# Four buffers for split halves, the first butterfly mix behind other slabs, and one row buffer for two biases

## What was changed

There are four buffers for the halves instead of three. ScalarE and VectorE split three parts of the next slab, instead of two, ahead of the work on a slab's result. The quarters of the first mix stand behind slabs 4, 6 and 7 (and a last one at the end) instead of behind slabs 3, 5 and 7; ScalarE's copies of them follow. The second bias row no longer has a buffer of its own: it is loaded into bcs after the first has been added.

```diff
@@ -56,7 +56,7 @@
 FEATS = 7 * KD + 2 * NT + 2 * H1
 PARTS = 4
 PART = SLAB // PARTS
-NSPLIT = 3
+NSPLIT = 4
 STREAM = GNN_SLABS + EXP_SLABS + CON_SLABS
 
 
@@ -173,12 +173,11 @@
             *mixes("_1c"),
             ("probs_by_source", [T, HEADS, T], F32))
 
-        *_, B0, B1, U, bias2 = phase(
+        *_, B0, B1, U = phase(
             *mixes("_2"),
             ("B0", [P, NT, T], F32),
             ("B1", [P, NT, T], F32),
-            ("U", [P, HID], F32),
-            ("bias2", [T, D], F32))
+            ("U", [P, HID], F32))
         V, by_node = phase(
             ("V", [P, HID], F32),
             ("by_node", [P, 2, NT * GRP], F32))
@@ -323,13 +322,14 @@
                 if i == 10:
                     sp.wait_ge(biased, 1)
                     sp.dma_start(bcs[:], A["rows"][1:2, :].broadcast_to([T, D])).then_inc(bias_in, 16)
-                    sp.dma_start(bias2[:], A["rows"][2:3, :].broadcast_to([T, D])).then_inc(bias_in, 16)
                 if i == 20:
                     sp.wait_ge(composed, 1)
                     coef(2)
                 if i == 24:
                     sp.wait_ge(composed, 2)
                     coef(3)
+                    sp.wait_ge(con_biased, 1)
+                    sp.dma_start(bcs[:], A["rows"][2:3, :].broadcast_to([T, D])).then_inc(bias_in, 16)
 
             sp.wait_ge(lo_ready, split_no(STREAM - SLOTS, PARTS - 1) + 1)
             sp.dma_start(ring[:, 0, 0:2048], A["w_down"]).then_inc(down_in, 16)
@@ -385,11 +385,10 @@
                 grow(nc.gpsimd, 3, s).then_inc(dn_high_grown, 1)
                 if s < STAGES - 1:
                     pool.wait_ge(dn_high_grown, s)
-            pool.wait_ge(bias_in, 32)
             pool.wait_ge(centered, 4)
-            nc.gpsimd.tensor_tensor(x[:], x[:], bcs[:], ALU.add).then_inc(pool_step, 1)
-            pool.wait_ge(pool_step, 4)
-            nc.gpsimd.tensor_tensor(x[:], x[:], bias2[:], ALU.add).then_inc(con_biased, 1)
+            for n in range(2):
+                pool.wait_ge(bias_in, 16 * (n + 1))
+                nc.gpsimd.tensor_tensor(x[:], x[:], bcs[:], ALU.add).then_inc(con_biased, 1)
             root(3)
             pool.wait_ge(ms_ready, 1)
             nc.gpsimd.tensor_tensor(rms[:], ms[:], minus_half[:], ALU.pow).then_inc(rms_ready, 1)
@@ -469,9 +468,9 @@
 
             for n in range(EXP_SLABS):
                 split_until(GNN_SLABS + n, PARTS)
-                if n >= 4 and n % 2 == 0:
-                    evac_up1((n - 4) // 2)
-                split_until(GNN_SLABS + n + 1, 2)
+                if n >= 5 and n % 2:
+                    evac_up1((n - 5) // 2)
+                split_until(GNN_SLABS + n + 1, 3)
                 act.wait_ge(part_used, PARTS * (GNN_SLABS + n + 1))
                 if n >= 2:
                     act.wait_ge(exp_turned, n - 1)
@@ -716,8 +715,9 @@
                 expand(n)
                 if n >= 1:
                     exp_turn(n - 1)
-                if n >= 3 and n % 2:
-                    up1((n - 3) // 2)
+                if n >= 4 and n % 2 == 0:
+                    up1((n - 4) // 2)
+            up1(2)
             exp_turn(7)
             up1(3)
 
@@ -1155,7 +1155,7 @@
                     ins.then_inc(composed, 1)
 
             for n in range(EXP_SLABS):
-                sub_until(GNN_SLABS + min(n + 2, EXP_SLABS), 2)
+                sub_until(GNN_SLABS + min(n + 2, EXP_SLABS), 3)
                 dve.wait_ge(exp_turned, n + 1)
                 nc.vector.tensor_tensor(B1[:, 4 * n:4 * n + 4, :],
                                         bank[4 + n % 2][:, 0:4 * T].rearrange("p (k t) -> p k t", t=T),
@@ -1235,7 +1235,7 @@
             for n in range(2):
                 cols = slice(n * BANK, (n + 1) * BANK)
                 if n == 0:
-                    dve.wait_ge(con_biased, 1)
+                    dve.wait_ge(con_biased, 2)
                     dve.wait_ge(con_half, 1)
                 else:
                     dve.wait_ge(part_used, PARTS * STREAM)
```

## The computation

```python
x = x + gnn0(layernorm(x))                     # dense attention, 7 weights of 1024 x 1024
h = layernorm(x) @ W_exp + b_exp               # 96 x 4096
h = butterfly(h, up_weights)                   # 12 stages of 2 x 2 mixes
h = gelu(h + up_bias)
h = butterfly(h, down_weights)                 # 12 stages
x = x + h @ W_con + b_con + down_bias          # 96 x 1024
x = x + gnn1(layernorm(x))                     # edge attention over 1,632 + 96 edges
x = x + layernorm(x) @ weight.T + pooled(layernorm(x)) @ disha
```

## The kernel as it stood

| what | value |
|---|---|
| median of 3 executions | 340.39 us (339.78 to 340.49) |
| profiled execution | 341.07 us, span 339.3 us |
| TensorE matmuls busy | 314.7 us, 93% of the span |
| VectorE busy | 253.7 us, 75% |
| ScalarE busy | 146.3 us, 43% |
| VectorE subtractions, L982 | 91 of 1247 ns on average |
| ScalarE roundings, L428 | 91 of 1048 ns on average |
| DMA, mean over the span | 247 GB/s |

### Its profile

The page is one execution under the profiler, slowest core; times in us unless marked ns, Lnnn a source line. Parts: engine busy times, 40 slices in busy tenths (PEclk is TensorE's granted clock), DMA queues, the critical chain, the costliest instruction groups (busy, mean ns, idle before and its releaser), DMA issues.

```text
span 339.3 us, 4633 instructions
## 1 busy us (share of the span) xinstructions
PE 314.7 (93%) x1938; PEld 213.8 (63%) x1938; DVE 253.7 (75%) x338; ACT 146.3 (43%) x166; POOL 26.3 (8%) x26
## 2 busy tenths in 40 slices
PE   7899998999998989859997899999999999999996
PEld 6335434485845566537665698877776676878553
DVE  4445899958896888993779977778888887745683
ACT  1232003434362627752876428667666706320031
POOL 2340000000000000000000069000000002000000
PEclk9999999999999999996999699999999999999999
DMA  8999999998747688878876910248888883300001
GB/s 297 395 400 430 414 430 401 421 348 286 282 156 277 247 311 290 309 300 333 277 274 239 398 52 2 76 104 311 334 317 267 320 282 91 161 0 0 2 0 46
DMA packets 8196, 83.84 MB, mean 247 GB/s; under 512 B 1136, under 2 KB 1776, under 8 KB 3184
## 3 DMA queue, kind: packets, MB, share of 16 engines
q1 hardware_dynamic: 7424, 80.48, 62.9%
q10 hardware_dynamic: 608, 1.37, 1.7%
q0 software_dynamic: 144, 1.70, 1.2%
HBM read 83.15 MB, written 0.39 MB: 246 GB/s over the span
## 4 chain that ended last, share of the span: by engine, by line
PE 67%; DVE 15%; ACT 6%; DMA 5%; issue 5%; POOL 1%; DVEq 0%; POOLq 0%
PE bank L556 11%; PE bank L558 10%; PE bank L557 9%; PE bank L560 8%; PE bank L702 6%; DMA ends<-in_ends 4%; DVE part_lo L982 4%; DVE ends L1043 3%; PE bank L726 3%; PE bank L895 3%; ACT part_hi L428 3%; PE bank L567 3%; PE bank L790 2%; ACT U L275 2%; PE bank L869 2%
## 5 line engine op out<-in xcount | busy, mean ns | idle before, releaser
L982 DVE TENSOR_TENSOR part_lo<-ring,part_hi 128x1024 fp32r<-128x1024 f32 x91 | 111.9, 1247 | 38.3 <-ACT part_hi L428 36.7
L428 ACT CAST part_hi<-ring 128x1024 fp32r<-128x1024 f32 x91 | 94.4, 1048 | 96.1 <-PE bank L558 71.2
L556 PE MATMUL bank<-part_hi,xT_hi 128*96 128x512 f32 x96 | 41.2, 429 | 8.0 <-DVE part_lo L982 6.3
L558 PE MATMUL bank<-part_hi,xT_lo 128*96 128x512 f32 x96 | 38.3, 399 | 0.0
L557 PE MATMUL bank<-part_lo,xT_hi 128*96 128x512 f32 x96 | 38.2, 398 | 0.0
L560 PE MATMUL bank<-ring,fm 128*96 128x512 f32 x84 | 37.8, 592 | 0.0
L560 PE MATMUL bank<-ring,xT 128*96 128x512 f32 x64 | 28.5, 593 | 2.2 <-DMA ring<-in_stream 2.2
L556 PEld LDWEIGHTS bank<-part_hi,xT_hi 128*96 128x96 f32 x96 | 15.8, 164 | 18.0 <-DVE part_lo L982 7.4
L560 PEld LDWEIGHTS bank<-ring,fm 128*96 128x96 f32 x84 | 13.4, 163 | 17.9 <-issue 17.0
L567 PE MATMUL bank<-ident 128*128 128x128 f32 x160 | 21.3, 293 | 1.6 <-POOL ident L357 1.6
L567 PEld LDWEIGHTS bank<-ident 128*128 128x128 f32 x160 | 20.6, 207 | 3.2 <-POOL ident L357 1.6
(11 more groups left out here) (187 smaller groups left out, 458.9 us busy)
## 6 DMA issues: line engine op xcount, KB each, us to landing
ring<-in_stream SPq DMA_DIRECT2D x32, 2048.0 KB, 8.5
early<-in_coef SPq DMA_DIRECT2D x4, 992.0 KB, 8.8
ends<-in_ends POOLq DMA_DIRECT2D x1, 1664.0 KB, 14.2
by_node<-in_ends ACTq DMA_DIRECT2D x1, 1248.0 KB, 7.3
up_low<-in_coef SPq DMA_DIRECT2D x1, 1024.0 KB, 13.6
up_high<-in_coef SPq DMA_DIRECT2D x1, 1024.0 KB, 12.7
dn_low<-in_coef SPq DMA_DIRECT2D x1, 1024.0 KB, 9.0
dn_high<-in_coef SPq DMA_DIRECT2D x1, 1024.0 KB, 8.5
```

What stands on the lines that cost most here:

```text
L428: nc.scalar.copy(part_hi[:, n % NSPLIT, :], ring[:, slot_of(i), c * PART:(c + 1) * PART]).then_inc(hi_ready, 1)
L556: nc.tensor.matmul(b, lhs[1][:, tile, :], hi[:, cols], start=start, stop=False)
L558: mm = nc.tensor.matmul(b, lhs[2][:, tile, :], hi[:, cols], start=False, stop=stop)
L982: nc.vector.tensor_tensor(part_lo[:, n % NSPLIT, :], ring[:, slot_of(i), c * PART:(c + 1) * PART], part_hi[:, n % NSPLIT, :].bitcast(F32), ...
```

## Measured

Run time went down by 3.3%.

The kernel went from 340.44 us to 328.59 us, a ratio of 0.9667 (95% interval 0.9627 to 0.9707). The profiled execution took 328.65 us, with a span of 326.9 us. Lines of the program moved by one: the slab's matmuls are now L555 to L557, the mix is L701, the roundings L427; the subtractions are still L982.

What follows compares the result with a forecast made beforehand. The prediction took TensorE to bound the stretch from about 126 to 196 us, held up by waits. It summed 340.4 - 5.7 - 3 = 331.7 us, held a little back for VectorE to give 332.0, range 329 to 336.5.

Steps and rivals of the forecast that it cites:

- TensorE bounds this stretch: Between about 126 and 196 us, TensorE sets the time, but is held up by waits for up_low and part_lo.
- an engine with room: VectorE, busy 21.53 of 27 us in the expansion, can take the work that hides the composition behind other slabs.
- The wait for up_low and the low clock: At the first mix, the 2.9 us wait and the half-speed mix (1.3) and slab matmuls (1.5) go: 5.7 us.
- I take 3 of the 5.4 us: Six TensorE waits for part_lo total 5.4 us; the third part split ahead should save 3 us of them.
- The low clock from 186 to 196 us stays: Mixes behind the last slab keep their order, so the low clock there remains; no gain counted.
- The other stages should gain little: Outside the stretch from 126 to 196 us, TensorE is nearly full, so little gain is expected.
- The bias rows lay off the path: Loading the second bias row later costs nothing, as coefficients and slabs wait for ring room there anyway.
- The strongest way to slower: One more 1.23 us subtraction before each slab's VectorE bias add, seven times: 8.6 us against 5.7 gained, 343.3 us; slower 0.04.

## Afterwards

### Why the prediction was right in direction and short in size

The forecast was 332.0 us, from 329 to 336.5; 328.59 us were measured. The main cause is that the loop from TensorE through ScalarE and VectorE back to TensorE was too tight in the expansion, and the change loosened it at two places that need each other. With the fourth buffer taken back out of the changed kernel, and all else left, it took 336.59 us instead of 328.59: 8.0 us. With only the order of the mix taken back it took 335.65 us: 7.1 us. The order alone, on three buffers, gained 3.4 us, and buffers and lookahead alone 4.0 us. Each half is worth about twice as much beside the other as alone, so the shares don't add up to 11.85.

The first place is the buffer. With three buffers a rounding waits until TensorE has used the part three before. In the slab at 138 us of the kernel before, 2.83 us pass from the end of a subtraction until the one three parts later can start: TensorE works on the part for 1.64 us, to the end of its last matmul, ScalarE rounds for 1.05 us, and the rest is handing over. VectorE has two more subtractions to do meanwhile, 2.28 us, so it stood still for 0.55 us. In the changed kernel these waits are gone; with the fourth buffer taken back out they return (0.53 us, four times).

The second place is the order, and it made the longest wait, 5.76 us. TensorE waited 2.9 us for VectorE to compose up_low and then ran the mix and the first matmuls of the next slab at the low clock; ScalarE's rounding waited for that slab's first part, and VectorE for the rounding. With buffers and lookahead but the old order, this wait was still 5.81 us; with the order alone, none was longer than 1.6 us. The 2.2 us that are left in the changed kernel are two waits, the longer (1.5 us) for a rounding that stands behind ScalarE's copies of the first mix.

One count holds all eight kernels together: VectorE's waits for roundings from 124 to 190 us, and the start of its last bias add of the expansion.

| kernel | median us | VectorE waits, us | last bias add at, us | its start less the waits, us |
|---|---|---|---|---|
| before | 340.44 | 13.2 | 188.91 | 175.7 |
| before, TensorE kept busy | 337.41 | 10.7 | 186.78 | 176.1 |
| three buffers, else as after | 336.59 | 8.3 | 185.67 | 177.4 |
| new order alone | 336.32 | 9.2 | 185.26 | 176.1 |
| old order, else as after | 335.65 | 8.4 | 185.13 | 176.7 |
| the same, TensorE kept busy | 332.17 | 5.6 | 181.99 | 176.4 |
| lookahead of two, else as after | 331.16 | 4.5 | 180.28 | 175.8 |
| after | 328.59 | 2.2 | 178.17 | 176.0 |

The difference stays within 1.7 us. VectorE's work in the stage is the same in all eight and its other waits are at most 0.2 us, so the stage ends later by what VectorE waits, whoever made it wait. The count says where the time lies, and not what made VectorE wait. Behind the stage, to the end of the span, the eight take 148.2 to 150.4 us.

Point by point:

- "TensorE bounds this stretch" was half of it. TensorE was the busiest engine there, but in this loop neither it nor VectorE could be full. VectorE was called an engine with room, 21.53 of 27 us busy; it had room because it was kept waiting, and the change filled it to 25.99 us. Asking what VectorE waited for would have shown 13.2 us of waits for roundings, of which 11.0 went.
- The wait for up_low and the low clock, sized 5.7 us (2.9 + 1.3 + 1.5), were sized well: in the changed kernel the wait is gone, the mix takes 1.50 instead of 2.83 us, and the slab behind it loses 1.4 us (6.99 us before for its 24 matmuls, 5.56 at 0.23 us each). The clock's share (1.3 + 1.5) is shown in the main: with small matmuls in the wait, and nothing else changed, the stretch from the first mix to the last bias add took 2.5 us less in the old kernel. The 2.4 us by which that kernel's median fell are no clean measure of it, as its last mix ran faster too (1.60 instead of 2.82 us). But the order alone does not bring 5.7 us. On three buffers it gained 3.4, since the slab then waited for its part instead (1.18 us) and the last mix for the bias add (2.44 us).
- The term that failed is "I take 3 of the 5.4 us" for the waits for part_lo. They fell by 4.3 us, to 1.1. The forecast put the 3 us down to the third part in hand and gave the fourth buffer no price of its own. The runs show the buffer at work: with three buffers, and the third part in hand, these waits were 5.2 us; with four buffers and only two parts in hand 2.7; with both 1.1. From the first split matmul of the expansion to the start of the third quarter of the mix, the kernel took 62.8 us before and 51.9 after. Of these 10.8 us, 2.9 + 1.3 + 1.4 + 4.3 = 9.9 are the terms so far. The other 0.9 is of the size of what restarts cost (the first matmul behind a wait takes 0.47 us, one in a row 0.23, and there were four fewer waits for part_lo), which is argued and not measured apart.
- "The low clock from 186 to 196 us stays" was wrong in part. From the start of the last mix to the start of the mix in the contraction (dn2), the kernel took 29.98 us before and 28.88 after, 1.1 us less, with the last mix at 2.56 instead of 2.82 us. This was not isolated.
- "The other stages should gain little" held: from dn2 to the end it took 119.5 us before and 118.9 after. The bias rows lay off the path, as forecast: the sum with the second row was ready at 205.3 us and taken at 260.9. The parts add up: the profiled spans differ by 12.4 us (339.3 and 326.9; the medians by 11.85), of which 10.8 lie before the third quarter of the mix, 1.1 between the last mix and dn2 and 0.6 behind that (and 0.1 the other way ahead of the expansion); 8.7 us had been put down.
- The strongest way to slower, one more subtraction ahead of each bias add, did not come true: in the changed kernel the lookahead of three was 2.6 us better than that of two. On three buffers it brought nothing (336.59 against 336.32 us).

### What to carry to other kernels

Where several engines pass tiles round a ring, add up one turn, from the buffer's release to the tile's being ready again, and compare it with the work that the next engine has meanwhile; a small gap that repeats round after round on an engine that "has room" was the sign of one buffer too few here. Such gaps made only 2.2 of the 13.2 us of waits before the change, yet without the fourth buffer the changed kernel took 8.0 us more. Moving a late consumer behind other work and giving that work its buffers should be tried together, as either alone here showed a third of the gain. A wait of TensorE is to be priced with the low clock behind it, here 2.9 us of wait and 2.5 to 2.8 us behind it.

### What the runs showed of the hardware that was not expected

After nearly the same wait ahead of the last mix, the mix took different times: 2.82 us after 1.64 us in the kernel before, 2.56 us after 1.63 us in the changed one, and, with a lookahead of two, full speed:

```profile
181.71 1.57 PE L701 MATMUL bank<-up_low,B 64*96 64x64 f32 x32 [1.62 <-ACT U L274]
```

Two waits of 2.91 and 3.67 us both ended in a mix of 2.83 us, at about half of the full 2.4 GHz (granted 0.51 and 0.57 from 152 to 159 us), while a single wait of 1.50 us between slabs with full matmuls on both sides, in the kernel before, was followed by matmuls of 0.23 us. Filling the earlier wait went with a faster last mix: in the kernel before, the last mix took 1.60 us after 1.63 us of waiting once small matmuls stood in the wait for up_low, and in the changed kernel with the old order 2.82 us after 2.06 us of waiting without such matmuls and 1.57 us after 2.04 us with them. That is one profiled execution of each, and the mean granted clock of the kernel before lay anywhere from 0.975 to 1.00 in its 36 executions, so what sets the clock after these waits stays open.
